# Other steps for the side work of windowed attention: placement tables of a one-core kernel

**Profile.** One profiled execution on the slowest core, in us unless ns is written; L12 is line 12 of the kernel. 1 busy time (PEld: TensorE's weight loads), 2 busy tenths in 40 slices (PEclk: granted clock), 3 DMA queues, 4 the chain that ended last, 5 costly groups with the idle time before them and its releaser, 6 DMA issues. The chain is left out here.

```text
span 2778.0 us, 58824 instructions
## 1 busy us (share of the span) xinstructions
PE 2609.2 (94%) x22868; PEld 1916.5 (69%) x22868; DVE 1270.0 (46%) x2752; ACT 1223.3 (44%) x3733; POOL 686.1 (25%) x668
## 2 busy tenths in 40 slices
PE   5999999999999999999699999999999969999996
PEld 3665666666666666666489888888988857667663
DVE  3656556565655656556433333333333233333335
ACT  3555545554554555454344344344334414444440
POOL 0334333433433343334121111111211111110110
PEclk8999999999999999999799999999999979999998
DMA  6211222222222221121411111110111035653338
GB/s 162 51 42 39 68 60 59 66 49 60 66 66 62 59 59 39 50 60 40 141 35 43 56 39 37 45 54 34 40 45 51 23 107 152 156 146 90 88 85 298
DMA packets 133859, 202.90 MB, mean 73 GB/s; under 512 B 39140, under 2 KB 118372, under 8 KB 132308
## 3 DMA queue, kind: packets, MB, share of 16 engines
q1 hardware_dynamic: 111624, 169.60, 22.4%
q10 hardware_dynamic: 22032, 30.47, 3.1%
HBM read 98.55 MB, written 63.70 MB: 58 GB/s over the span
## 5 line engine op out<-in xcount | busy, mean ns | idle before, releaser
L466 ACT ACTIVATE prob<-ps,nmax 98x196 f32<-98x196 f32 (+2 forms) x1056 | 433.4, 425 | 486.4 <-DVE nmax L546 486.3
L435 POOL TENSOR_TENSOR prob<-prob,rinv 98x784 f32<-98x784 f32 (+2 forms) x264 | 393.9, 1492 | 814.8 <-DVE rinv L552 814.6
L724 PE MATMUL ps<-xT,wqkv 128*128 128x512 f32 (+2 forms) x1008 | 408.6, 547 | 8.6 <-ACT xT L477 7.2
L546 DVE TENSOR_REDUCE nmax<-ps 98x4 f32<-98x784 f32 (+2 forms) x264 | 255.7, 969 | 184.1 <-PE ps L790 176.2
L724 PEld LDWEIGHTS ps<-xT,wqkv 128*128 128x128 f32 x1008 | 182.8, 192 | 149.8 <-issue 107.4
L1097 ACT ACTIVATE p_hid<-psp,p_fc1b 128x512 f32<-128x512 f32 x192 | 132.1, 688 | 343.0 <-PE psp L1208 229.5
L790 PE MATMUL ps<-kaug,qaug 64*98 64x196 f32 (+2 forms) x2496 | 239.1, 343 | 35.8 <-DVE attnT L583 17.2
L1206 PE MATMUL psp<-p_w_hi,p_hid_hi 128*128 128x384 f32 x768 | 266.5, 347 | 0.0
L790 PEld LDWEIGHTS ps<-kaug,qaug 64*98 64x98 f32 (+2 forms) x2496 | 146.2, 146 | 163.8 <-issue 136.7
L1207 PE MATMUL psp<-p_w_lo,p_hid_hi 128*128 128x384 f32 x768 | 258.9, 337 | 0.0
L1208 PE MATMUL psp<-p_w_hi,p_hid_lo 128*128 128x384 f32 x768 | 258.8, 337 | 0.0
(11 more groups left out here) (144 smaller groups left out, 4328.9 us busy)
## 6 DMA issues: line engine op xcount, KB each, us to landing
ztm<-z SPq DMA_DIRECT2D x68, 192.0 KB, 3.5
y<-yo ACTq DMA_DIRECT2D x17, 768.0 KB, 3.4
xr<-in_x SPq DMA_DIRECT2D x16, 768.0 KB, 4.6
qaug<-qst SPq DMA_DIRECT2D x96, 128.0 KB, 2.3
qaug<-wst SPq DMA_DIRECT2D x96, 128.0 KB, 2.4
x<-xr SPq DMA_DIRECT2D x16, 768.0 KB, 3.6
p_xt<-x SPq DMA_DIRECT2D x64, 192.0 KB, 3.0
x<-p_xt SPq DMA_DIRECT2D x64, 192.0 KB, 2.3
```

The costliest lines, as they stand in the source:

```text
L435: nc.gpsimd.tensor_tensor(pr, pr, rinv[0:nq, q % 3, :].unsqueeze(2).to_broadcast([nq, GH, KEYS]), ALU.mult).then_inc(prob_ready, 1)
L466: last = nc.scalar.activation(prob[0:nq, q % 3, head, :], ps[0:nq, 2 * (q % 2) + head % 2, (head // 2) * KEYS:(head // 2 + 1) * KEYS], ACT ...
L546: nc.vector.tensor_reduce(nmax[0:nq, q % 3, :].rearrange("p (a b) -> p a b", b=2), src, AX.X, ALU.max, negate=True).then_inc(max_ready, 1)
L724: last = nc.tensor.matmul(ps[:, bank, 0:size], wqkv[:, c, base:base + P], xT[:, parity, c, first:first + size], start=(c == 0), stop=(c == ...
```

**Timings so far.**

| what | before |
|---|---|
| median of 3 runs | 2778.25 us (2774.77 to 2778.31) |
| time of the profiled execution, its span | 2779.81 us, 2778.0 us |
| TensorE (PE) busy | 2609.2 us, 94% |
| VectorE (DVE) busy | 1270.0 us, 46% |
| ScalarE (ACT) busy | 1223.3 us, 44% |
| GpSimd (POOL) busy | 686.1 us, 25% |
| mean granted TensorE clock | 0.98 of full speed |

**Reference program.**

```python
xn = layer_norm(x, norm1_w, norm1_b)              # padded to 42x42, cut into 9 windows of 14x14
qkv = win @ qkv_w + qkv_b                         # 12 heads of 32 channels
attn = einsum(q * scale, k) + rel_h + rel_w       # rel_*: products of q with position tables
out = softmax(attn) @ v @ proj_w + proj_b
x = x + out
x = x + gelu(layer_norm(x) @ fc1_w + fc1_b) @ fc2_w + fc2_b
X = dht(x); X = two block-diagonal layers with relu and a soft threshold; x = x + dht(X) / size
```

**Change tried.** Only the placement tables differ. Each list gives, task by task, the step in which the task is issued; the second and third argument of place() are the image (1 is the next, -1 the one before) and the group of heads. No instruction is added or taken away.

```diff
-place("transpose", 1, 0, [9, 10, 12, 12, 14, 15, 16, 20, 22, 23])
-place("project", 0, 1, [0, 1, 2, 2, 3, 3, 3, 4, 5, 5, 6, 7, 7, 7, 8])
-place("project", 0, 2, [8, 9, 10, 11, 13, 14, 15, 16, 16, 16, 18, 19, 20, 21, 21])
-place("project", 1, 0, [24, 24, 25, 25, 28, 29, 29, 29, 29, 29, 30, 31, 31, 32, 32])
-place("out", -1, 0, [13, 17, 17, 19, 22, 26, 27, 29])
-place("spread", 1, 0, [0, 0, 0, 0, 3, 3, 3, 4, 4, 4])
-place("normalise", 1, 0, [8, 8, 8, 9, 9, 9, 10, 11, 12, 12])
+place("transpose", 1, 0, [9, 12, 13, 15, 16, 17, 18, 21, 23, 23])
+place("project", 0, 1, [0, 0, 1, 2, 3, 4, 4, 4, 5, 5, 6, 7, 7, 7, 8])
+place("project", 0, 2, [8, 9, 10, 11, 12, 14, 15, 15, 15, 16, 18, 19, 19, 21, 22])
+place("project", 1, 0, [25, 26, 27, 27, 27, 28, 29, 29, 29, 29, 29, 30, 30, 32, 32])
+place("out", -1, 0, [13, 17, 20, 20, 22, 24, 28, 31])
+place("spread", 1, 0, [0, 0, 2, 3, 3, 3, 3, 3, 3, 4])
+place("normalise", 1, 0, [8, 8, 8, 8, 10, 11, 12, 12, 14, 17])
 INVERSE_AT = 6
-RESIDUAL = {23: (0, 0), 24: (0, 1), 25: (0, 2), 26: (0, 3), 0: (-1, 4), 1: (-1, 5), 2: (-1, 6), 3: (-1, 7)}
+RESIDUAL = {24: (0, 0), 25: (0, 1), 26: (0, 2), 27: (0, 3), 2: (-1, 4), 3: (-1, 5), 4: (-1, 6), 5: (-1, 7)}
```

**Estimate beforehand.** The prediction took TensorE as the limit in attention, busy 293.19 of 300 us at full granted clock. Its terms, 7 + 3 - 5 = 5 us gained, gave 2773 us against 2778.25 before, with a range of 2759 to 2787 us.

**After the run.** Run time stayed within half a per cent, up by 0.33%.

| what | before | after |
|---|---|---|
| median | 2778.25 us | 2786.99 us (2784.54 to 2794.72) |
| ratio, 95% interval | 1 | 1.0033 (1.0023 to 1.0042) |
| profiled execution, its span | 2779.81, 2778.0 us | 2786.84, 2785.0 us |
| PE busy | 2609.2 us | 2622.5 us |

What follows compares the result with a forecast made beforehand.

Steps and rivals of the forecast that it cites:

- That only idle time could move: In attention TensorE's instructions stay as they are, so only the idle time between them, about 6.8 us in 300, can change.
- The 28 us of idle time: TensorE's idle time over the 1250 us of attention, scaled up from about 6.8 us in 300.
- Waits for attention outputs: Scores waiting until VectorE has read an earlier unit's attention output, 15.2 us: about half would go, 7 us.
- Small waits for banks: Where two transposes or a projection and a transpose no longer share a step, 2 to 4 us would go.
- The wait at the turn: Between w1 and the next image's first scores, idle time grows by 1.1 us, 8 us over 7 turns; loss put at 5.
- give-back: At the turn, part of 8 us returns: the output rows' store starts two steps later, no longer beside w's DMA.
- The strongest other side: The turn costs its full 8 us and clustered pieces starve the softmax chain: 2787 us; slower by over 0.2%: 0.24.

**Why the prediction was wrong.**

**That only idle time could move.** The forecast held TensorE's busy time fixed, since no instruction was added, and summed idle time alone. This is the step that failed. In attention the idle time fell by 5.4 us (44.0 to 38.6), close to the 5 us forecast, but the busy time of the same matmuls rose by 13.5 us (1238.81 to 1252.29). The difference, 8.1 us, is nearly all of the 8.7 us by which the medians differ. The forecast took the full granted clock of one quiet stretch of 300 us as given for all of attention, and had no term for the clock. The 28 us of idle time that it scaled up from there were 44.0 us, which did not enter its sum.

**The main cause is TensorE's clock at the turn of the image.** The first scores of an image wait for the DMAs of its k and w. In the changed kernel TensorE stood idle for 1.6 to 2.4 us there. Behind that its granted clock was at half speed (1.2 in place of 2.4 GHz) for some us at six of seven turns, against one of seven before. The output projection that the change had put right behind the wait then took 3.92 us in place of 2.20 (turn 6). Summed over the turns, the lost clock time (full less granted clock, times the time) is 17.1 us after and 1.7 us before. The one image whose clock did not fall took 160.72 us, against 160.78 us before.

With eight extra matmuls that kept TensorE at work through the same wait (its waits on the softmax chain moved ahead of them), the changed kernel took 2774.16 us in place of 2786.99, faster than before (ratio 0.9983, 0.9974 to 0.9992), with the full clock at every turn. With twelve, which outlast the wait at most turns, it took 2778.77 us. The kernel before, with nothing changed but two small DMAs a turn that serve nothing and lengthen the wait, took 2793.23 us, 14.0 us more. The wait grew by 7.6 us and the busy time by 7.1 us. With only the projections of the next image, the output projections and the residual steps taken from the change, TensorE also waited 2.08 us for ScalarE in step 20 of six images. Its clock fell behind each of these waits too, and the kernel took 2818.35 us.

The Trainium skill, page "TensorE: Matmul & The Clock Gate", section "What's actually happening", describes two clock levels, 1.2 and 2.4 GHz, between which a gate chooses by how busy the array has been of late. The trace agrees: single scores and projections take near to twice their time behind the wait. The same page of the Trainium skill, section "Loop structure matters more than you think", counts a long wait for a DMA between matmuls as what lets TensorE go cold. Here such waits of 1.6 to 2.4 us, each after some 150 us of nearly unbroken work, were followed by a fall of the clock at six of seven turns.

**Waits for attention outputs.** Forecast: 7 us of them would go. Over attention they fell from 17.2 to 11.1 us, so this nearly held. With the last output projection alone put back to step 29 they were 17.3 us again, hence the piece in step 31 is what saved them.

**Small waits for banks.** Forecast 2 to 4 us. Only the waits of the q, k and v projections for position products went, 1.4 us in all; the transposes of v still waited 3.9 us for VectorE. This term was too large.

**The wait at the turn.** Forecast: 1.1 us longer per turn by the work that no longer fills it, 5 us in all after some give-back. At turns 2 to 7 the sum of this wait rose from 7.4 to 12.0 us, 4.6 us, but the first turn became shorter (3.35 to 1.89 us), which leaves 3.2 us. The direction was right and the size somewhat too large. The reason for the give-back was wrong: the store of output rows had cost these DMAs nothing to speak of. In the kernel before it was issued right behind them on the same queue, and a DMA of w took 2.3 us to landing (median at turn 6), as it did after. The length of the wait comes from the queue: 16 issues in 11.3 us, and 2.3 us from the last of them to its landing. That the idle time came out near the forecast is partly luck, as the terms for the banks and for the turn were both too large and of opposite sign.

**The strongest other side**, a slower kernel at 2787 us, named nearly the measured time, but by idle time from a full turn and crowded pieces. Idle time fell, so the mechanism was another, and the agreement of the number is luck.

**What to carry to other kernels.**

Where TensorE is the limit and its instructions stay the same, add up busy and idle time apart: if busy time moved, look at the granted clock in short stretches around the longest idle spots before and after. A wait of about 2 us in a stage that otherwise runs nearly without a break can cost as much again in clock as in idle time (here 13.9 us idle and 17.1 us of clock over seven turns), so first keep TensorE at work through it, with side work placed ahead of the wait, and only then save small waits elsewhere. Move side work away from in front of a wait on DMAs only if something of equal length takes its place.

**What the runs showed of the hardware.**

- The length of the idle time alone did not decide whether the clock fell. In the changed kernel 1.91 us at 541 us cost nothing, and 1.59 us at 864 us left the stretch at 0.77. Its fall at 171 us came behind shorter waits of 1.14, 0.39 and 0.93 us, all within 7.1 us. With the last output projection in step 29, each of turns 2 to 7 had a wait of 1.08 us, and the clock fell at one of the six. What else decides was not tried.
- DMAs of 2, 28, 98 and 128 KB held SyncE's queue for about 0.6 us each, whatever their size (one of 2 KB in the train above took 1.65 us). So sixteen of them took 11.3 us to issue, against 2.3 us from issue to landing for one of w. Two more of 512 bytes took 1.93 us of the queue together, at turn 6.
- fp32 matmuls of 128x120 that TensorE only ran to stay at work cost 0.24 us each (2.84 us for twelve).
